# A fused graph layer and ternary feed-forward on one core: VectorE takes every sixth in-place scaling of a product bank while the neighbour sums run

## The chip, the core and the metric

The kernel runs on one core of one Trainium2 chip. The core has TensorE (PE, matrix products, results into eight PSUM banks), VectorE (DVE), ScalarE (ACT), GpSimd (POOL) and SyncE (SP, which only issues DMAs here). Each engine works through its own instructions strictly in order; they meet at semaphores. The metric is device time in microseconds of the core. The kernel before took 1811.42, 1826.8 and 1832.73 us in three runs, median 1826.8.

## The reference

6250 nodes with 512 features, 106,250 edges (50,000 each way and a loop per node). All that follows is in f32:

```python
x = x + gnn(_layernorm(x), src, dst, ...)
x = x + ffn(_layernorm(x)[None], w_gate, w_up, w_down)[0]

def gnn(x, src, dst, W_self, b_self, W_neigh, gamma, beta, alpha):
    agg = segment_sum(x[src], dst, 6250)
    neigh = agg / max(deg, 1)
    h = x @ W_self + b_self + neigh @ W_neigh
    h = layernorm(h) * gamma + beta
    return where(h >= 0, h, alpha * h) + x

def ffn(x, w_gate, w_up, w_down):          # 512 -> 1408 -> 512
    h = silu(x @ q(w_gate).T) * (x @ q(w_up).T)
    return h @ q(w_down).T                 # q: -1, 0 or 1 times the mean |w| of each 128 inputs of a row
```

What matters here is `q`: a weight is a ternary number times a scale that differs from one group of 128 inputs to the next.

## The kernel before

**Two parts.** The first part (to about 367 us) normalises x, writes a table x @ W_neigh to memory and makes the weights ternary. The second part, in which the change lies, walks through 49 blocks of 128 nodes. A block is a slot `t` of 18 ticks (`TICKS`), and every engine's program is written out by the same two loops, `for t in range(SLOTS): for k in range(TICKS)`, so an engine's order is the order of the ticks.

**The neighbour sums.** POOL gathers 18 tiles of 128 table rows for each block by indirect DMA (L832). PE multiplies them with one-hot matrices into the bank `agg_ps` in two bursts per slot, after ticks 8 and 17 (`sum_burst`, L987). VectorE makes the one-hot matrices of the next block (`one_hot`, L1382), counts edges from them (`count_edges`, L1391), and does the layer norm of the finished block as small pieces, one or two per tick (`norms`, L1565 to L1637). ScalarE does the wide pieces between (L1213, L1219, L1224, L1233). The result x1 is normalised again and split in a high and a low f16 half: `norm_x1` and `high_x1` on ScalarE, then `low_x1` on VectorE (L1549). Two DMA transposes (L684) turn the halves into `x1T`.

**The feed-forward.** It runs one chunk behind, in the same slots. Chunk 0 is one block, the other twelve are four blocks (512 columns, the last 490). Its products are transposed: 11 tiles of 128 hidden rows for gate (w = 0) and up (w = 1) with four groups of 128 inputs each, then four output tiles (`kind` "down") with 11 groups each. Per chunk that is 132 steps of two matmuls (L1088 the high half, L1089 the low half). All groups of one tile add up in one of six banks `f_ps0` to `f_ps5`. Since the groups have different scales, the bank is multiplied in place by the ratio of the scales between one group and the next, per partition. So the step that follows in a bank waits until some engine has multiplied it:

```python
if BY_VECTOR[before]:
    pe.wait_ge(v_scaled, NTH[before])      # L1047
else:
    pe.wait_ge(a_scaled, NTH[before])      # L1049
```

The six banks take turns, so that between two steps of one bank PE has up to five steps in other banks. There are 13 x 106 = 1378 such in-place products. Those of ScalarE are L1183, those of VectorE L1523. The last group of a tile is not scaled so: ScalarE takes the gate tile through silu (L1193), VectorE multiplies it with the up tile (L1531), ScalarE rounds it to f16 (L1208), VectorE takes the rest (L1544), and ScalarE takes out the down tiles (L1198).

**Who scales which.** L218 to L225 decide it. `SLOT_OF[s]` is the slot of step s; `SLOT_OF[s] < BLOCKS` means that neighbour sums still run. In the kernel before ScalarE has all products of those slots (to about 1687 us), and in the tail behind them VectorE has two of five.

The table of steps with their ticks (`AT`, L111 to L153) is worked out from fixed paces, and does not look at who scales.

Of the kernel before, what the change touches and what calls it, by code (L numbers as in the profile page):

```python
# [41 lines left out]
def build(nc, x, src, dst, W_self, b_self, W_neigh, gamma, beta, alpha, w_gate, w_up, w_down, out):  # L42
# [6 lines left out]
    BLOCKS = -(-N // P)  # L49
# [119 lines left out]
    SLOT_OF = {s: t for (t, k), steps in AT.items() for s in steps}  # L169
# [45 lines left out]
    def is_last(kind, g):  # L215
        return kind == "own" or g == GROUPS_OF[kind] - 1

    BY_VECTOR, NTH = {}, {}  # L218
    counts, products = [0, 0], 0
    for s, (c, kind, i, g, w, bank_of) in enumerate(FSTEPS):  # L220
        if not is_last(kind, g):
            by = False if SLOT_OF[s] < BLOCKS else products % 5 in (1, 3)
            products += 1
            counts[by] += 1
            BY_VECTOR[s], NTH[s] = by, counts[by]  # L225
# [1466 lines left out]
```

## Time and profile before

| | |
|---|---|
| median of three runs | 1826.8 us |
| the profiled execution | 1812.78 us (span 1811.0 us) |
| PE busy | 1515.5 us (84%) |
| VectorE busy | 1058.9 us (58%) |
| ScalarE busy | 1182.7 us (65%) |
| POOL busy | 969.2 us (54%) |
| mean granted clock of PE | 0.931 of full |

A matmul's row lasts longer than it holds up the next one: the ends of matmul rows are modelled and rows overlap, so the distance from start to start is PE's real pace, and "busy" is not peak. The same holds to a lesser degree for VectorE and ScalarE, whose rows overlap by some 0.07 us when they follow without a pause. An engine's idle time is put down to what came last before its next instruction; "remote" and "issue" mean that the profile has no event for it.

### The profile page before, as it was taken

The page shows a single profiled execution, that of the slowest core. Times are in us where ns is not written, and L with a number is a line of the kernel's source. Part 1 is how long each engine was busy: PE and PEld are TensorE (multiplying, and loading weights), DVE is VectorE, ACT ScalarE, POOL GpSimd, SP SyncE. Part 2 cuts the span into 40 slices and gives each one's busy share as a digit, 9 for nine tenths or more (in the row PEclk, how much of TensorE's full clock was granted, in tenths as well). Part 3 has the DMA queues.
Part 4 walks back from the last instruction along what each step waited for, and adds up shares of the span by engine and source line. Part 5 has one row for each costly group of instructions (what it writes and reads, how often), then busy time and mean ns, then how long its engine had stood idle before and what let it go on. Part 6 is the DMA issues. An engine that isn't in the chain of part 4 may idle for free.

```text
span 1811.0 us, 22718 instructions
## 1 busy us (share of the span) xinstructions
PE 1515.5 (84%) x6819; PEld 625.7 (35%) x6820; DVE 1058.9 (58%) x2254; ACT 1182.7 (65%) x2250; POOL 969.2 (54%) x944
## 2 busy tenths in 40 slices
PE   7999978967888889879797898788876877877897
PEld 3454423433332333323233333233332232332343
DVE  8888526544555665554664555547465455473866
ACT  5477300146676777858786686677775876877886
POOL 1623366655556656556675665566656547665000
PEclk9999999987998999989998999899998988998999
DMA  9779488975767777667676777576667657776101
GB/s 284 254 231 273 143 308 272 284 229 151 207 175 222 200 193 219 189 188 216 194 210 184 225 205 197 161 224 190 191 174 211 182 173 200 202 193 173 39 9 40
DMA packets 199788, 353.88 MB, mean 195 GB/s; under 512 B 92380, under 2 KB 94144, under 8 KB 199666
## 3 DMA queue, kind: packets, MB, share of 16 engines
q0 software_dynamic: 70560, 231.27, 44.7%
q1 hardware_dynamic: 129106, 121.15, 22.3%
q8 instruction: 56, 0.92, 0.2%
q14 instruction: 66, 0.54, 0.1%
HBM read 295.79 MB, written 39.62 MB: 185 GB/s over the span
## 4 chain that ended last, share of the span: by engine, by line
PE 62%; issue 12%; ACT 10%; DVE 5%; another core or an unknown queue 4%; DMA 3%; SPq 2%; DVEq 0%; ACTq 0%
PE f_ps L1088 18%; PE f_ps L1089 17%; PE f_ps L879 14%; PE agg_ps L987 10%; ACT f_ps L1183 6%; DMA x1T<-hsx 2%; PE side_ps L1030 1%; ACT acc L1193 1%; ACT hT L1208 1%; DVE acc L1531 1%; DVE nmr L1278 1%; DMA edges<-dst_pad 1%; PE agg_ps L875 1%; DMA node_table<-work 1%
## 5 line engine op out<-in xcount | busy, mean ns | idle before, releaser
L832 POOL DMA_INDIRECT rows<-node_table,idx x882 | 899.9, 1020 | 566.9 <-issue 257.9
L1183 ACT ACTIVATE f_ps<-f_ps,ratio 128x512 f32<-128x512 f32 (+2 forms) x1305 | 773.8, 658 | 344.1 <-PE f_ps L1089 166.6
L1088 PE MATMUL f_ps<-x1T,tern 128*128 128x512 f16 (+2 forms) x1144 | 431.5, 381 | 157.7 <-DMA x1T<-hsx 43.1
L1089 PE MATMUL f_ps<-x1T,tern 128*128 128x512 f16 (+2 forms) x1144 | 429.1, 379 | 3.0 <-issue 3.0
L987 PE MATMUL agg_ps<-rows,hot 128*64 128x512 f16 x2058 | 286.6, 416 | 15.1 <-issue 13.3
L1531 DVE SCALAR_TENSOR_TENSOR acc<-f_ps,scl,acc 128x512 f32<-128x512 f32 (+2 forms) x143 | 102.2, 716 | 297.7 <-PE f_ps L1089 177.8
L1088 PE MATMUL f_ps<-hT,tern 128*128 128x512 f16 (+2 forms) x572 | 220.9, 388 | 50.0 <-issue 23.7
L1088 PEld LDWEIGHTS f_ps<-x1T,tern 128*128 128x128 f16 x1144 | 113.4, 99 | 405.3 <-issue 174.6
L1089 PE MATMUL f_ps<-hT,tern 128*128 128x512 f16 (+2 forms) x572 | 219.3, 386 | 2.1 <-issue 2.1
L987 PEld LDWEIGHTS agg_ps<-rows,hot 128*64 128x64 f16 x2058 | 125.9, 119 | 178.8 <-issue 105.6
L1089 PEld LDWEIGHTS f_ps<-x1T,tern 128*128 128x128 f16 x1144 | 114.5, 100 | 93.1 <-issue 23.2
L1544 DVE TENSOR_TENSOR hT<-acc,hT 128x512 f16<-128x512 f32 (+2 forms) x143 | 93.3, 652 | 70.9 <-ACT hT L1208 58.2
L1193 ACT ACTIVATE acc<-f_ps,scl 128x512 f32<-128x512 f32 (+2 forms) x143 | 97.7, 683 | 42.8 <-PE f_ps L1089 24.3
L1391 DVE TENSOR_REDUCE degs<-hot 128x128 f16<-128x1408 f16 x49 | 124.5, 2541 | 0.0
L879 PE MATMUL f_ps<-wself,xj 128*128 128x512 f32 x208 | 119.6, 658 | 2.8 <-issue 1.7
L1088 PEld LDWEIGHTS f_ps<-hT,tern 128*128 128x128 f16 x572 | 58.0, 101 | 183.0 <-issue 72.1
L795 POOL TENSOR_TENSOR hsx<-hsx 128x512 f16<-128x512 f16 x33 | 39.1, 1187 | 111.5 <-DMA tern<-hsx 54.1
L1208 ACT ACTIVATE hT<-acc 128x512 f16<-128x512 f32 (+2 forms) x143 | 88.8, 621 | 7.1 <-DVE acc L1531 5.8
L1224 ACT ACTIVATE work<-x,nmn,rsn 128x512 f32<-128x512 f32 x49 | 40.2, 820 | 73.2 <-DVE nmn L1605 45.0
L1382 DVE TENSOR_TENSOR hot<-dstl,node_j 128x1408 f16<-128x1408 f16 x49 | 79.2, 1617 | 0.0
L1565 DVE SCALAR_TENSOR_TENSOR work<-agg_ps,inv,hsx 128x512 f32<-128x512 f32 x49 | 36.7, 748 | 68.7 <-PE agg_ps L987 58.7
L1089 PEld LDWEIGHTS f_ps<-hT,tern 128*128 128x128 f16 x572 | 58.3, 102 | 52.2 <-issue 15.7
(186 smaller groups left out, 1616.7 us busy)
## 6 DMA issues: line engine op xcount, KB each, us to landing
rows<-node_table,idx POOLq DMA_INDIRECT x882
hsx<-own_rows SPq DMA_DIRECT2D x49, 256.0 KB
hsx<-in_x SPq DMA_DIRECT2D x48, 256.0 KB
out_nodes<-work SPq DMA_DIRECT2D x48, 256.0 KB, 2.2
node_table<-work SPq DMA_DIRECT2D x30, 256.0 KB, 4.9
xj<-xnt_rows SPq DMA_DIRECT2D x26, 256.0 KB
acc<-own_rows SPq DMA_DIRECT2D x23, 256.0 KB
own_rows<-acc SPq DMA_DIRECT2D x23, 256.0 KB
```

Source lines behind the costliest of these rows:

```text
L832: pool.indirect_dma_start(out=rows[:, at, :], out_offset=None, in_=table[:, :], in_offset=bass.IndirectOffsetOnAxis(ap=of, axis=0)).then_i ...
L879: return pe.matmul(to[:, :], turned_rows[:, k, :], weight[:, k, :], start=(k == 0), stop=(k == KT - 1), skip_group_check=True)
L987: mm = pe.matmul(agg_ps[lo:lo + HN, :], hot[:, b % 2, i, lo:lo + HN], rows[:, row_at(b, tile_of(h, i)), part * D:(part + 1) * D], start=(p ...
L1088: pe.matmul(to, lhs, parts[0], start=g == 0, stop=False, skip_group_check=True)
L1089: pe.matmul(to, lhs, parts[1], start=False, stop=True, skip_group_check=True).then_inc(p_ff, 1)
L1183: act.activation(ps, ps, ACT.Copy, scale=ratio[:, w if up else 2, j:j + 1]).then_inc(a_scaled, 1)
L1193: act.activation(acc[:, 0, u % 2, 0:width], ps, ACT.Silu, scale=scl[:, 0, j:j + 1]).then_inc(a_silu, 1)
L1208: act.activation(hT[:, 0, f, 0:width], acc[:, 1, u % 2, 0:width], ACT.Copy).then_inc(a_hi, 1)
L1382: dve.tensor_tensor(by_half(hot[:, b % 2]), windows(b), by_half(node_j[:, None, :].broadcast_to((P, ROUNDS, P))), ALU.is_equal).then_inc(v ...
L1391: dve.tensor_reduce(degs[:, :], hot[:, b % 2].rearrange("p i m -> p m i"), AX.X, ALU.add).then_inc(v_degs, 1)
L1531: dve.scalar_tensor_tensor(out=acc[:, 1, u % 2, 0:width], in0=ps, scalar=scl[:, 1, j:j + 1], in1=acc[:, 0, u % 2, 0:width], op0=ALU.mult, ...
L1544: dve.tensor_tensor(hT[:, 1, f, 0:width], acc[:, 1, u % 2, 0:width], hT[:, 0, f, 0:width], ALU.subtract).then_inc(v_hlo, 1)
```

## The change

One line: in the slots in which neighbour sums run, VectorE takes the products whose number leaves 3 when divided by 6.

```diff
--- before.py
+++ after.py
@@ -219,7 +219,7 @@
     counts, products = [0, 0], 0
     for s, (c, kind, i, g, w, bank_of) in enumerate(FSTEPS):
         if not is_last(kind, g):
-            by = False if SLOT_OF[s] < BLOCKS else products % 5 in (1, 3)
+            by = products % 6 == 3 if SLOT_OF[s] < BLOCKS else products % 5 in (1, 3)
             products += 1
             counts[by] += 1
             BY_VECTOR[s], NTH[s] = by, counts[by]
```

By that table 199 products go from ScalarE to VectorE: 181 of 128 x 512 and 18 of 128 x 128 (chunk 0). ScalarE's L1183 falls from 1305 to 1106, VectorE's L1523 rises from 73 to 272. The tail's 73 are the same steps as before. PE's instructions, the DMAs and POOL's are the same; PE waits at 199 steps on another semaphore.

In both programs VectorE stands as follows at the end of block 24, the last one of chunk 6, whose x1T PE needs for its next chunk. Before:

```order
L1512 TENSOR_TENSOR work<-side_ps,x1 128x512
L1613 SCALAR_TENSOR_TENSOR work<-work,rsn,beta_b 128x512
L1531 SCALAR_TENSOR_TENSOR acc<-f_ps4,scl,acc 128x512
L1544 TENSOR_TENSOR hT<-acc,hT 128x512
L1382 TENSOR_TENSOR hot<-dstl,node_j 128x1408
L1549 SCALAR_TENSOR_TENSOR hsx<-work,hsx 128x512
L1391 TENSOR_REDUCE degs<-hot 128x128
L1624 SCALAR_TENSOR_TENSOR hsx<-work,neg_alpha,hsx 128x512
L1629 SCALAR_TENSOR_TENSOR x1<-work,hsx 128x512
```

and in the changed program:

```order
L1512 TENSOR_TENSOR work<-side_ps,x1 128x512
L1613 SCALAR_TENSOR_TENSOR work<-work,rsn,beta_b 128x512
L1531 SCALAR_TENSOR_TENSOR acc<-f_ps4,scl,acc 128x512
L1544 TENSOR_TENSOR hT<-acc,hT 128x512
L1382 TENSOR_TENSOR hot<-dstl,node_j 128x1408
L1523 TENSOR_SCALAR f_ps0<-f_ps0,ratio 128x512
L1549 SCALAR_TENSOR_TENSOR hsx<-work,hsx 128x512
L1391 TENSOR_REDUCE degs<-hot 128x128
L1624 SCALAR_TENSOR_TENSOR hsx<-work,neg_alpha,hsx 128x512
L1629 SCALAR_TENSOR_TENSOR x1<-work,hsx 128x512
```

A product of bank `f_ps0` now stands between the one-hot matrices and `low_x1` (L1549).

On ScalarE, around the `residual` (L1213) of slot 31, the program before reads:

```order
L1183 ACTIVATE f_ps2<-f_ps2,ratio 128x512
L1183 ACTIVATE f_ps3<-f_ps3,ratio 128x512
L1213 ACTIVATE hsx<-hsx,nmr,rstd1 128x512
L1183 ACTIVATE f_ps5<-f_ps5,ratio 128x512
L1183 ACTIVATE f_ps0<-f_ps0,ratio 128x512
L1183 ACTIVATE f_ps1<-f_ps1,ratio 128x512
L1183 ACTIVATE f_ps2<-f_ps2,ratio 128x512
L1183 ACTIVATE f_ps3<-f_ps3,ratio 128x512
L1224 ACTIVATE work<-x1,nmn,rsn 128x512
L1198 ACTIVATE yT<-f_ps5,scl 128x512
L1183 ACTIVATE f_ps0<-f_ps0,ratio 128x512
L1233 ACTIVATE hsx<-work 128x512
```

and the changed one:

```order
L1183 ACTIVATE f_ps2<-f_ps2,ratio 128x512
L1213 ACTIVATE hsx<-hsx,nmr,rstd1 128x512
L1183 ACTIVATE f_ps5<-f_ps5,ratio 128x512
L1183 ACTIVATE f_ps0<-f_ps0,ratio 128x512
L1183 ACTIVATE f_ps1<-f_ps1,ratio 128x512
L1183 ACTIVATE f_ps2<-f_ps2,ratio 128x512
L1183 ACTIVATE f_ps3<-f_ps3,ratio 128x512
L1224 ACTIVATE work<-x1,nmn,rsn 128x512
L1198 ACTIVATE yT<-f_ps5,scl 128x512
L1233 ACTIVATE hsx<-work 128x512
```

Two products are gone from this stretch: that of `f_ps3` ahead of the residual, and that of `f_ps0` between the down tile and `high_x1` (L1233).

## Rows read from the trace of the kernel before

**Rows 1.** Busy time by stretch: with neighbour sums, and the tail.
```profile
core 0: us, PE busy (x) PEld busy (x) DVE busy (x) ACT busy (x) POOL busy (x), PEclk, DMA share, GB/s
367.00:1687.00 1320.00, 1079.18 (x5238) 423.11 (x5237) 718.66 (x1533) 947.54 (x1666) 798.99 (x780) 0.92 0.68 194
1687.00:1811.00 124.00, 104.55 (x493) 47.66 (x491) 92.26 (x160) 92.59 (x157) 0.00 (x0) 0.96 0.09 28
```

**Rows 2.** The page's chain that ended last, its lines.
```profile
PE f_ps L1088 18%; PE f_ps L1089 17%; PE f_ps L879 14%; PE agg_ps L987 10%; ACT f_ps L1183 6%; DMA x1T<-hsx 2%; PE side_ps L1030 1%; ACT acc L1193 1%; ACT hT L1208 1%; DVE acc L1531 1%; DVE nmr L1278 1%; DMA edges<-dst_pad 1%; PE agg_ps L875 1%; DMA node_table<-work 1%
```

**Rows 3.** PE's waits over the whole span: us in total, times, longest.
```profile
PE f_ps L1088 <- ACT f_ps L1183: 63.9, 69, 5.1
PE f_ps L1088 <- DMA x1T<-hsx: 43.1, 9, 8.1
...
PE f_ps L1088 <- DVE acc L1531: 13.1, 15, 1.9
...
PE f_ps L1088 <- DVE f_ps L1523: 0.9, 3, 0.4
```

**Rows 4.** ScalarE's products L1183: durations, its idle time, who waited for it.
```profile
L1183 ACT ACTIVATE f_ps<-f_ps,ratio x1305: 324/666/828, 367.5 to 1798.2; 128x512 f32<-128x512 f32 x163, 128x128 f32<-128x128 f32 x16, 128x490 f32<-128x490 f32 x8
its engine sat idle before it (us, times) until:
  PE f_ps L1089: 166.6, 147
  remote: 99.0, 44
  issue: 51.1, 31
...
  PEld f_ps L1088: 168.7, 230
```

**Rows 5.** Timeline of ScalarE and PE where PE waits on each product.
```profile
811.59 6.46 ACT L1183 ACTIVATE f_ps<-f_ps,ratio 128x512 f32<-128x512 f32 x11
...
814.63 0.39 PE L1088 MATMUL f_ps<-x1T,tern 128*128 128x512 f16 x1
...
815.21 0.39 PE L1088 MATMUL f_ps<-x1T,tern 128*128 128x512 f16 x1
...
818.71 0.66 ACT L1183 ACTIVATE f_ps<-f_ps,ratio 128x512 f32<-128x512 f32 x1 [0.66 <-PE f_ps L1089]
```

**Rows 6.** Timeline of PE where no wait holds it: two steps.
```profile
1452.00 0.38 PE L1088 MATMUL f_ps<-x1T,tern 128*128 128x512 f16 x1
1452.22 0.38 PE L1089 MATMUL f_ps<-x1T,tern 128*128 128x512 f16 x1
1452.43 0.38 PE L1088 MATMUL f_ps<-x1T,tern 128*128 128x512 f16 x1
```

**Rows 7.** VectorE's products L1523 in the tail, and one on its timeline.
```profile
L1523 DVE TENSOR_SCALAR f_ps<-f_ps,ratio x73: 724/736/761, 1687.0 to 1796.4; 128x490 f32<-128x490 f32 x42, 128x512 f32<-128x512 f32 x31
...
1715.56 0.75 DVE L1523 TENSOR_SCALAR f_ps<-f_ps,ratio 128x512 f32<-128x512 f32 x1
1716.22 0.68 DVE L1544 TENSOR_TENSOR hT<-acc,hT 128x512 f16<-128x512 f32 x1
```

**Rows 8.** VectorE's timeline at the end of block 24.
```profile
1015.69 0.75 DVE L1531 SCALAR_TENSOR_TENSOR acc<-f_ps,scl,acc 128x512 f32<-128x512 f32 x1 [2.13 <-PE f_ps L879]
...
1016.96 1.62 DVE L1382 TENSOR_TENSOR hot<-dstl,node_j 128x1408 f16<-128x1408 f16 x1
1018.50 0.68 DVE L1549 SCALAR_TENSOR_TENSOR hsx<-work,hsx 128x512 f16<-128x512 f32 x1
1019.10 2.50 DVE L1391 TENSOR_REDUCE degs<-hot 128x128 f16<-128x1408 f16 x1
...
1023.01 0.69 DVE L1634 BATCH_NORM_STATS2 st<-x 128x6 f32<-128x512 f32 x1
```

**Rows 9.** VectorE's L1531, who waited for it.
```profile
  PEld f_ps L1088: 23.5, 21
```

**Rows 10.** Two stretches of 25 us; the column before the last two is the granted clock.
```profile
1375.00:1400.00 25.00, 13.59 (x51) 4.83 (x49) 17.14 (x37) 9.11 (x14) 18.14 (x18) 0.73 0.76 215
...
1425.00:1450.00 25.00, 20.59 (x97) 6.15 (x97) 11.60 (x24) 20.72 (x36) 15.17 (x16) 1.00 0.70 200
```

**Rows 11.** PE's timeline inside the first of them.
```profile
1387.83 0.59 PE L1088 MATMUL f_ps<-x1T,tern 128*128 128x512 f16 x1 [5.56 <-DMA x1T<-hsx]
1388.20 0.63 PE L1089 MATMUL f_ps<-x1T,tern 128*128 128x512 f16 x1
```

## Prediction

> **What bounds the kernel now.** I read the busy times by stretch first. From 367 to 1687 us, where all 199 moved products lie, PE is busy 1079 of 1320 us (82%), ScalarE 948 (72%), VectorE 719 (54%) [rows 1]. No engine is full, so what counts is who waits for whom and when. The chain that ended last is mostly PE's own matmuls; ScalarE's in-place products L1183 hold 6% of the span in it, which is 0.06 x 1811 = 109 us [rows 2]. PE's waits say the same from the other side: it stood 63.9 us in 69 waits for L1183, against 43.1 us for x1T and 13.1 us for VectorE's L1531 [rows 3]. Its weight loads, which run ahead of the matmuls, waited 230 times for L1183 [rows 4]. The timeline shows what such a stretch looks like. From 811.59 us ScalarE makes 11 products in 6.46 us without a pause, 0.59 us each, and PE starts a step each 0.58 us (814.63, 815.21) [rows 5]. Where nothing holds PE, it starts one each 0.43 us (1452.00, 1452.43) [rows 6]. So ScalarE is slower per step than PE, and is the bound whenever a run of plain steps is longer than what the six banks can buffer. The neighbour bursts, in which no product is made, let it catch up again.
>
> But ScalarE is not always the late one. Before L1183 it idled 166.6 us for PE's products, and 99.0 and 51.1 us for reasons without an event [rows 4]. At 818.71, right behind the stretch above, it waits 0.66 us for PE [rows 5]. Such waits the change can't touch.
>
> **What the change takes from ScalarE.** 181 wide products at 0.59 us [rows 5] and 18 narrow ones at about 0.32 us (the shortest L1183 took 0.324 us [rows 4]): 107 + 6 = 113 us. Its 948 us fall to 835, 63% of the stretch.
>
> **What that gives PE.** A price from below: the chain's 109 us of L1183 shrink by the share that is moved, 199 of 1305 or 15%: 17 us. A price from above: in a stretch that ScalarE bounds, six steps now cost it 5 x 0.59 = 2.95 us, 0.49 per step, against PE's 0.43. Of the excess of 0.16 us per step, 0.10 goes, 62%. Of the 63.9 us of waits [rows 3] that is 40 us. I take 28, the middle, since I can't say which waits are of this kind: the longest of them (5.1 us) is surely no matter of 0.16 us steps.
>
> **What VectorE pays.** The same operation took 736 ns in the tail, and the next one started 0.66 us behind it (1715.56, 1716.22) [rows 7]: 181 x 0.66 + 18 x 0.3 = 125 us. VectorE goes from 719 to 844 us, 64% of the stretch: equal to ScalarE, and still no bound by its mean. [...]
>
> **Where VectorE is late.** This is the main cost. VectorE is in order, and a product waits for what stands ahead of it. The bad place is from the one-hot matrices to the statistics of x1: at block 24 it ran from 1016.96 to 1023.70 without an idle of weight, with single rows of 1.62 and 2.50 us [rows 8]. By the order of the changed program 45 of the 199 products stand directly behind one of these rows (8 behind L1382, 7 behind L1391, 10 behind L1624, 12 behind L1629, 8 behind L1634). PE, if nothing else holds it, is back at the bank after five other steps, 5 x 0.43 = 2.15 us [rows 6]. A product made somewhere during the 2.50 us row waits 1.25 us on average, is multiplied in 0.74 and is ready at 2.0 us: just in time. Made at the row's start it is ready at 3.24, which is 1.1 us late. So the price is between 0 (PE is busy with a burst, or waits anyway) and 45 x 1.1 = 50 us. I take a third, 16 us: PE's neighbour bursts and its other waits lie in some of these places, and the average product is in time.
>
> **What is queued behind a moved product.** VectorE now also waits for PE in front of each of them, and its other work waits behind. That work has cover: L1531 as it is stands idle for PE most of the time (2.13 us at 1015.69 [rows 8]), so a product of 0.66 us ahead of it mostly fills a pause. Where it doesn't, PE pays: it waited for L1531 in 15 matmuls and 21 weight loads [rows 3, 9]. From 0 to 21 x 0.66 = 14 us; I take 5, since more than half of the pauses swallow it whole.
>
> **x1T at a chunk's start.** PE waits for it at 9 of 12 chunks, 43.1 us [rows 3]. Its last link but one is L1549, and at block 24 that started in the row behind L1382, with no idle between [rows 8]. The changed order puts a product exactly there: 0.66 us later, 1:1. Not all chunks have one. From 0 to 12 x 0.66 = 8; I take 2. ScalarE's `high_x1`, which comes ahead of it, is earlier with a lighter queue; I count nothing for that.
>
> **The sum.** -28 + 16 + 5 + 2 = -5 us. Against the profiled execution's own 1812.8 us that is 1808. But that execution is a fast one: the median is 14 us above it. From the median the sum gives 1822. I forecast the middle, 1815 us, no measurable change.
>
> **Rivals.** One percent (18 us) is about what a measurement of this kernel can tell from no change.
>
> *ScalarE relieved, VectorE in time.* For it: the tail, where VectorE takes two of five and PE waited for L1523 only 0.9 us [rows 3]; the upper price of 40 us; silu's L1193 and the down tiles come forward in the same queue. The late products then cost little, 5 us. A gain on top is the clock. After a wait of 5.56 us PE's next two matmuls started 0.37 us apart instead of 0.22, and that stretch had a mean clock of 0.73 against 1.00 in another [rows 6, 10, 11]. [...] Time: -40 + 5 + 2 = -33, 1780 from the profiled execution and 1794 from the median, so 1787. Against: ScalarE's 317 us of idle time ahead of L1183 [rows 4] say that it is often PE's product that is late.
>
> *VectorE late.* The other side. The place is the 6.7 us from L1382 to L1634. If the 45 products are 1.1 us late each, and L1531 pays in full: -28 + 50 + 14 + 3 = +39, and 1852 to 1866; with the gain's upper price +27. It decides against the change from a mean lateness of (18 + 28 - 7) / 45 = 0.87 us on. For it: each moved product makes VectorE itself later for the next, and a PE that is no longer held by ScalarE comes back to the bank sooner. Against: average product just in time. The likely size is +28, counted from the middle of the two times before (1820): 1848.
>
> *It changes nothing because both engines wait for PE.* If most of the 63.9 us are waits in which ScalarE itself waited for a product, the gain is the 17 us of the chain or less, and the late products cost the same. This ends within 1% and is part of the forecast.
>
> **How the numbers follow.** The terms lie near each other with opposite signs, so the forecast within 1% has 0.42, of which 0.12 is the last rival. The relief outweighs by more than 1% with 0.35: both its prices are measured waits. VectorE's lateness outweighs with 0.23: it needs two doubtful terms near their upper ends. The forecast's own range is 15 us to either side, 1800 to 1830. The full range reaches to the first rival's 1787, a little beyond for a larger gain from the clock, and to the likely size of the second: 1785 to 1848.
>
> **What would show it.** Right: L1523 has 272 rows, ScalarE is busy some 110 us less and VectorE some 135 us more (by rows that overlap); PE's waits for L1183 fall from 63.9 us to about 35, and in their place there are waits for L1523 of 10 to 25 us, most behind L1391, L1624 and L1629; stretches of plain steps run at 0.49 us each. Waits for x1T stay at 40 to 47 us. Wrong upwards: waits for L1523 or L1531 above 50 us. Wrong downwards: waits for L1183 below 25 us and a mean clock above 0.94. Quite wrong: L1523 takes well over 0.75 us beside ScalarE's rows on the banks.

## The result, and the profile after

| | median, 19 runs each | span of the profiled execution | granted clock |
|---|---|---|---|
| before | 1817.3 us (1797.2 to 1834.5) | 1811.0 us | 0.931 |
| after | 1826.8 us (1810.4 to 1843.1) | 1841.3 us | 0.918 |

The ratio is 1.007, 95% interval 1.004 to 1.010: the change costs 10 us by the medians and 13 by the ratio. Here and below a ratio goes only by the runs within 1.5% of the fastest of their kernel, which leaves out more of the 19 to 29 runs of the kernel before than of those of a version, so it can differ from the quotient of the medians of all runs; where that bears on a reading, both are given. The forecast was 5 us of gain, "no measurable change", 1815 us. The time lies in its range, but the loss is real and on the other side. The profiled execution of after lies near the top of its runs, 16 us above their median. So of its 30 us over the profile of before less than half are the change, and small differences of single rows are weak evidence.

What each engine does is as forecast. The page's busy times (us, share of the span, instructions):

```profile
PE 1506.7 (82%) x6819; PEld 646.1 (35%) x6820; DVE 1175.4 (64%) x2453; ACT 1078.0 (59%) x2051; POOL 961.8 (52%) x944
```

In before, VectorE (DVE) had 1058.9 us and ScalarE (ACT) 1182.7 us: +117 and -105 us, against +125 and -113 in the prediction's working. By stretch (busy us of each engine; the column before the last two is the granted clock; to set beside [rows 1]):

```profile
367.00:1687.00 1320.00, 1041.92 (x5097) 430.78 (x5095) 820.47 (x1695) 814.76 (x1419) 785.52 (x773) 0.90 0.67 193
```

Both engines stand at 62% now. PE got through 5097 matmuls in the 1320 us in place of 5238, at a mean clock of 0.90 in place of 0.92. Its waits over the span (us in total, times, longest; to set beside [rows 3]):

```profile
PE f_ps L1088 <- ACT f_ps L1183: 73.6, 59, 7.6
PE f_ps L1088 <- issue: 59.4, 58, 8.2
PE f_ps L1088 <- DMA x1T<-hsx: 36.9, 9, 6.0
PE side_ps L1030 <- issue: 36.3, 15, 4.3
PE f_ps L1088 <- DVE f_ps L1523: 19.3, 16, 2.6
PE f_ps L1088 <- DVE acc L1531: 16.4, 13, 3.8
```

There are fewer waits for ScalarE's products (69, now 59), but they are not shorter in sum: 63.9, now 73.6 us. New are 19.3 us for VectorE's products. These sums are too low, since some waits of either kind stand under "issue" or another name. Counted from the records instead (gaps of PE over 0.15 us, from 367 us on, that end 0.04 to 0.16 us behind the end of a row of VectorE, ScalarE or GpSimd), 99.5 us end with a product of ScalarE in before and 88.0 in after, and 30.0 us in after with one of VectorE. In the second profile of the changed kernel, which is told of below, these are 63.9 and 37.9 us. So two executions of one kernel differ here by more than the change does. The page's chain (shares of the span by line, to set beside [rows 2]) has less of L1183, 4% for 6%, which is 35 us less, and in its place L1523, L1391 and L1382, none of which stood among the lines shown of before:

```profile
PE f_ps L1088 16%; PE f_ps L1089 16%; PE f_ps L879 13%; PE agg_ps L987 10%; ACT f_ps L1183 4%; DMA x1T<-hsx 2%; DVE f_ps L1523 1%; PE side_ps L1030 1%; DVE acc L1531 1%; DMA edges<-dst_pad 1%; DVE degs L1391 1%; DVE hot L1382 1%; ACT acc L1193 1%; SPq L684 1%
```

Where the relief of ScalarE went shows in the idle time ahead of its products, L1183 of after (to set beside [rows 4]):

```profile
L1183 ACT ACTIVATE f_ps<-f_ps,ratio x1106: 322/662/792, 372.1 to 1828.5; 128x512 f32<-128x512 f32 x160, 128x128 f32<-128x128 f32 x15, 128x490 f32<-128x490 f32 x10
its engine sat idle before it (us, times) until:
  PE f_ps L1089: 219.6, 172
  issue: 100.9, 50
  remote: 98.3, 36
```

It stood 219.6 us for PE (before 166.6) and 100.9 us without an event (51.1): 103 us more, which is nearly all of the 105 us that were taken from it. In the code a product on ScalarE waits for PE's step and nothing else, so ScalarE was given time and spent it ahead of products that PE had not made yet.

And the prediction's bad place exists. VectorE's timeline at the end of a stage of after, then PE's (start, us, engine, line; in brackets the idle time before):

```profile
947.24 2.56 DVE L1391 TENSOR_REDUCE degs<-hot 128x128 f16<-128x1408 f16 x1
949.72 0.74 DVE L1624 SCALAR_TENSOR_TENSOR hsx<-work,neg_alpha,hsx 128x512 f32<-128x512 f32 x1
950.38 0.68 DVE L1544 TENSOR_TENSOR hT<-acc,hT 128x512 f16<-128x512 f32 x1
950.98 0.68 DVE L1629 SCALAR_TENSOR_TENSOR x<-work,hsx 128x512 f32<-128x512 f32 x1
951.59 0.75 DVE L1523 TENSOR_SCALAR f_ps<-f_ps,ratio 128x512 f32<-128x512 f32 x1
```

```profile
950.26 0.38 PE L1089 MATMUL f_ps<-hT,tern 128*128 128x512 f16 x1
952.39 0.39 PE L1088 MATMUL f_ps<-hT,tern 128*128 128x512 f16 x1 [1.75 <-DVE f_ps L1523]
```

PE comes back to the bank at 950.6 us, VectorE is still two rows away from it, and PE stands 1.75 us. By the records there are twelve gaps over 1.2 us that end with such a product (the view names it for seven of them), and eleven have L1391 among the four VectorE rows ahead of the product. In the second profile it is nine of eleven.

A second kind of wait had no place in the prediction at all. L1030 turns a finished output tile back; its next one waits until VectorE has added the last (L1512). Another stage of after, VectorE and PE:

```profile
1261.38 2.52 DVE L1391 TENSOR_REDUCE degs<-hot 128x128 f16<-128x1408 f16 x1
1263.82 0.74 DVE L1531 SCALAR_TENSOR_TENSOR acc<-f_ps,scl,acc 128x512 f32<-128x512 f32 x1
1264.47 0.74 DVE L1624 SCALAR_TENSOR_TENSOR hsx<-work,neg_alpha,hsx 128x512 f32<-128x512 f32 x1
1265.13 0.75 DVE L1523 TENSOR_SCALAR f_ps<-f_ps,ratio 128x512 f32<-128x512 f32 x1
1265.80 0.68 DVE L1512 TENSOR_TENSOR work<-side_ps,x 128x512 f32<-128x512 f32 x1
```

```profile
1261.88 0.38 PE L1089 MATMUL f_ps<-x1T,tern 128*128 128x512 f16 x1
1266.58 0.87 PE L1030 MATMUL side_ps<-identf,yT 128*128 128x128 f32 x3 [4.32 <-issue]
```

The view calls the releaser "issue", but PE starts 0.10 us after L1512's end at 1266.48. Taken together from the records (gaps over 0.3 us ahead of L1030 that end with L1512): 13 gaps, 25.1 us in before and 34.9 us in after. In each of them PE starts 0.10 us after L1512's end.

### The profile page after: what moved, and what is told of

Same layout as the page of the kernel before. It is cut to its first block, busy times and chain, and to the rows that moved or that the text cites. A ratio compares the mean times of both kernels' runs of the same rounds, so it can differ in the third digit from the quotient of the medians.

```text
span 1841.3 us, 22718 instructions
## 1 busy us (share of the span) xinstructions
PE 1506.7 (82%) x6819; PEld 646.1 (35%) x6820; DVE 1175.4 (64%) x2453; ACT 1078.0 (59%) x2051; POOL 961.8 (52%) x944
## 4 chain that ended last, share of the span: by engine, by line
PE 57%; issue 13%; DVE 8%; ACT 8%; another core or an unknown queue 6%; DMA 4%; SPq 3%; DVEq 0%; ACTq 0%
PE f_ps L1088 16%; PE f_ps L1089 16%; PE f_ps L879 13%; PE agg_ps L987 10%; ACT f_ps L1183 4%; DMA x1T<-hsx 2%; DVE f_ps L1523 1%; PE side_ps L1030 1%; DVE acc L1531 1%; DMA edges<-dst_pad 1%; DVE degs L1391 1%; DVE hot L1382 1%; ACT acc L1193 1%; SPq L684 1%
## 5 line engine op out<-in xcount | busy, mean ns | idle before, releaser
L1183 ACT ACTIVATE f_ps<-f_ps,ratio 128x512 f32<-128x512 f32 (+2 forms) x1106 | 661.8, 646 | 436.1 <-PE f_ps L1089 219.6
L1088 PE MATMUL f_ps<-x1T,tern 128*128 128x512 f16 (+2 forms) x1144 | 435.4, 385 | 149.7 <-issue 43.8
L1089 PE MATMUL f_ps<-x1T,tern 128*128 128x512 f16 (+2 forms) x1144 | 434.1, 384 | 7.4 <-issue 7.3
L1523 DVE TENSOR_SCALAR f_ps<-f_ps,ratio 128x512 f32<-128x512 f32 (+2 forms) x272 | 196.6, 724 | 259.3 <-PE f_ps L1089 178.1
L1088 PE MATMUL f_ps<-hT,tern 128*128 128x512 f16 (+2 forms) x572 | 222.7, 392 | 72.3 <-ACT f_ps L1183 45.4
L1088 PEld LDWEIGHTS f_ps<-x1T,tern 128*128 128x128 f16 x1144 | 115.6, 101 | 363.5 <-issue 149.0
L1089 PE MATMUL f_ps<-hT,tern 128*128 128x512 f16 (+2 forms) x572 | 221.5, 390 | 5.4 <-issue 5.2
L1531 DVE SCALAR_TENSOR_TENSOR acc<-f_ps,scl,acc 128x512 f32<-128x512 f32 (+2 forms) x143 | 102.1, 715 | 148.3 <-PE f_ps L1089 60.9
L1089 PEld LDWEIGHTS f_ps<-x1T,tern 128*128 128x128 f16 x1144 | 115.8, 101 | 114.0 <-issue 36.0
L1391 DVE TENSOR_REDUCE degs<-hot 128x128 f16<-128x1408 f16 x49 | 124.4, 2539 | 0.0
L1088 PEld LDWEIGHTS f_ps<-hT,tern 128*128 128x128 f16 x572 | 58.7, 103 | 182.6 <-ACT f_ps L1183 76.7
L1089 PEld LDWEIGHTS f_ps<-hT,tern 128*128 128x128 f16 x572 | 58.8, 103 | 69.8 <-issue 26.6
L1382 DVE TENSOR_TENSOR hot<-dstl,node_j 128x1408 f16<-128x1408 f16 x49 | 79.2, 1617 | 0.0
```

The lines of the kernel that those rows point to most:

```text
L1088: pe.matmul(to, lhs, parts[0], start=g == 0, stop=False, skip_group_check=True)
L1089: pe.matmul(to, lhs, parts[1], start=False, stop=True, skip_group_check=True).then_inc(p_ff, 1)
L1183: act.activation(ps, ps, ACT.Copy, scale=ratio[:, w if up else 2, j:j + 1]).then_inc(a_scaled, 1)
L1382: dve.tensor_tensor(by_half(hot[:, b % 2]), windows(b), by_half(node_j[:, None, :].broadcast_to((P, ROUNDS, P))), ALU.is_equal).then_inc(v ...
L1391: dve.tensor_reduce(degs[:, :], hot[:, b % 2].rearrange("p i m -> p m i"), AX.X, ALU.add).then_inc(v_degs, 1)
L1523: dve.tensor_scalar(ps, ps, ratio[:, w if up else 2, j:j + 1], None, ALU.mult).then_inc(v_scaled, 1)
```

## The experiments

Two theories stood at the start. **A**: the relief of ScalarE is real, and products that come late behind VectorE's long rows eat it. **B**: ScalarE's products wait for PE anyway, so there is little relief to have. **C** came with them: what costs is not the moved product's own lateness but all the other work of VectorE behind it. Every group of runs has its own runs of the kernel before on the same chip: medians of 1811.9, 1815.4 and 1811.2 us for the first three groups, 1841.8 and 1840.7 us on the two slower chips of the last two. So times are compared inside a group, and ratios across groups. A difference in us is the ratio's, times 1812 to 1840 us, unless it is said to be of the medians. In code `...` stands for lines that are not shown.

### The relief alone

```
+if SLOT_OF[s] < BLOCKS and products % 6 == 3:
+    UNSCALED.add(s)          # no engine scales it, PE does not wait for it
+    ...
```

> The kernel before, but the 199 products that the change moves are scaled by nobody and TensorE doesn't wait for them (this part of the computation is left out). It is the relief alone. Theory A (ScalarE's queue holds TensorE, and late products on VectorE eat the gain up): 20 to 40 us faster than before. Theory B (where TensorE waits for ScalarE, ScalarE itself is waiting for a product, so a shorter queue frees little): at most 10 us faster. Theory C (VectorE's other work is delayed by the added load and waits, the relief is real): 20 to 40 us faster, as A.

1781.5 us, ratio 0.985 (0.979 to 0.991): 27 us below the kernel before, 30 by the medians. The prediction had 28 for this term. B falls. It is six runs, and the interval reaches from -16 to -38 us.

### VectorE's load alone

```
+if s in SIXTH:
+    ...                      # waits for the dummy before it, and for nothing else
+    dve.bn_stats(st_d[:, :], gamma_b[:, 0:width]).then_inc(v_load, 1)
```

> The kernel before, with all products on ScalarE, and at the 199 places in VectorE's order an added batch-norm statistic of 128 x 512 (about 0.69 us, or of 128 x 128) over gamma into a tile of its own, which waits for nothing that is late. It is the load alone: some 125 us more on VectorE. Theory A: up to 5 us slower (only L1531, L1549 and the like are later). Theory B: up to 10 us slower. Theory C: 10 to 25 us slower.

1825.8 us, ratio 1.012 (1.007 to 1.017): 22 us above, but 14 by the medians of all runs. Nothing here is late for a product, nothing new is waited for; 199 instructions (128 us of VectorE in a kernel where it is busy 58%) cost 22 us, 0.11 us each (14 us and 0.07 by the medians). The prediction's terms for this were 5 + 2. The dummies are a little lighter than the products, whose 199 added rows take 143 us in after.

### VectorE's waits alone

```
+if s in SIXTH:
+    dve.wait_ge(p_ff, s + 1)
```

> The kernel before, with all products on ScalarE, and at the 199 places VectorE waits for TensorE's step as it does in the change, but works nothing. It is the order alone: VectorE can't run ahead of TensorE there. Theories A and B: within 5 us of before, since VectorE has idle time to catch up. Theory C: 5 to 15 us slower.

1793.6 us, ratio 0.992 (0.987 to 0.996): 15 us *below* the kernel before. No theory had that. The next group asked whether holding VectorE back is a gain as such:

> The kernel before (ScalarE scales every product), with VectorE made to wait for TensorE's semaphore of every in-place product of the main stage, some 1300 places in place of the 199 of the earlier kernel with waits only, which came out 15 us faster. If holding VectorE's row back in step with TensorE is itself a gain, this gains more: 15 to 30 us below the kernel before. If the earlier gain came from a few places alone or is chance, it is between -10 and +5. If VectorE's own row has little to spare (theory C), each wait delays what is queued behind it and the time is 10 to 40 us above.

1818.8 us, ratio 1.008 (1.003 to 1.012): with the wait at each of ScalarE's in-place products the kernel is slower (3 us by the medians of all runs). So it isn't. What does go with the gain is the granted clock, which every execution lists. The 12 runs of the kernel with waits only had a mean of 0.9325, the 23 of the kernel before beside them 0.9270. A straight line through those 23 runs falls by 16.5 us for each 0.01 of clock, so 9 of the 15 us go with the clock. A line through its own 12 runs is steeper, and at a clock of 0.926, just below the lowest of these runs, both lines stand at 1813.6 us. So by the one line 9 of the 15 us and by the other all of them go with a higher clock. Whether the clock makes the time or the time the clock, and why it is higher here, the runs don't say.

### The place of the products

```
-by = products % 6 == 3
+if TICK_OF[s] not in range(10, 15):     # late_place: in range(10, 15)
+    chosen += 1
+    by = chosen % 9 in (2, 6)           # late_place: chosen % 3 != 0
```

> The change with 198 products on VectorE, but none of them in ticks 10 to 14 of a slot, where VectorE works through the one-hot matrices, the edge count and the end of the norm (there two of nine of the others are taken). Theory A: VectorE is in time for nearly all, so 15 to 30 us faster than before. Theory B: within 8 us of before. Theory C: as the change itself, 5 to 15 us slower than before.

198 products, 1795.4 us, ratio 0.994 (0.990 to 0.998): 11 us below the kernel before, 17 by the medians.

> 204 wide products go to VectorE, as many as in the change, but all of them in the five ticks (10 to 14) of each stage in which VectorE has its own long pieces (the one_hot and count_edges pieces of 1.6 to 2.5 us and the low_x1 work). Theory A (what costs is a product that stands late behind a long piece of VectorE's row): 30 to 50 us above the kernel before, with PE's waits for VectorE's products at 40 to 70 us in place of 19. Theory C (what costs is the added VectorE time itself, by what is queued behind it, wherever it stands): +5 to +20 us, as the change itself, and waits for VectorE's products below 30 us. No effect of place: within 5 us of the change itself in this same call.

204 products, 1897.5 us, ratio 1.052 (1.045 to 1.059): 94 us above (82 by the medians), far beyond the 50 us that A had as its upper end. The same number of products is worth -11 or +94 us by where they stand. The change itself, run again beside it:

> The changed kernel itself, as the measure that the three others of this call are held against on the same chip. Both theories expect its first ratio again: 1.007, between 1.004 and 1.010, so 7 to 18 us above the kernel before.

1824.5 us, ratio 1.005 (1.001 to 1.010), +10 us. PE's waits in the kernel with products in ticks 10 to 14:

```profile
PE f_ps L1095 <- issue: 67.9, 78, 4.8
PE f_ps L1095 <- ACT f_ps L1190: 65.6, 66, 5.7
PE f_ps L1095 <- DMA x1T<-hsx: 53.5, 10, 7.8
PE side_ps L1037 <- issue: 43.8, 13, 7.9
PE f_ps L1095 <- DVE f_ps L1530: 43.5, 39, 3.0
```

(Line numbers are higher by a few: L1095, L1190, L1530 and L1037 are L1088, L1183, L1523 and L1030.) By the view VectorE's products account for 43.5 of 94 us, counted from the records for 59. So there is more than their own lateness, and two kernels with load alone, at the same places, tell how much:

> The kernel before with an idle VectorE statistics instruction of 128x512 put in at the places where the kernel with spared ticks (no product in ticks 10 to 14) has its products; ScalarE still scales everything and VectorE waits for nothing new. The same load at the change's own places gave +22 us. Theory A (only what stands in the crowded ticks delays anyone): -5 to +5 us. Theory C (the load costs wherever it stands): +15 to +22 us; the gain of the spared-tick kernel would then be due to lateness alone.

1818.0 us, ratio 1.003 (0.998 to 1.008): +6 us.

> The kernel before with 204 idle statistics instructions on VectorE, all in ticks 10 to 14, at the places of the kernel that came out 94 us (to 5.2%) slower with products there; ScalarE scales everything, nothing new is waited for. If those 94 us are late products, the load alone costs +10 to +35 us here. If they are the work queued behind (one_hot, count_edges, low_x1 and the next products of the row), it costs +60 to +95.

1855.1 us, ratio 1.024 (1.016 to 1.031): +43 us, between the two expectations. In ticks 10 to 14 a statistics instruction that nobody waits for costs 43 / 204 = 0.21 us, elsewhere 6 / 198 = 0.03 us. Of the change's own 199 places 48 lie in ticks 10 to 14 (counted from the kernel's table), and at these two prices load alone at its places should cost 48 x 0.21 + 151 x 0.03 = 15 us; it measured 22 by the ratio and 14 by the medians. If the costs add, 43 of the 94 us are work queued behind. The other 51, and what the relief gave, are then PE's waits for late products and VectorE's own new waits for PE together; no run parts these two.

### The change without PE's wait for VectorE

```
+if s in UNSCALED:                       # scaled by nobody
+    dve.wait_ge(p_ff, s + 1)
+    ...
+    dve.bn_stats(st_d[:, :], gamma_b[:, 0:width]).then_inc(v_load, 1)
```

> At the change's 199 places nobody scales the product and TensorE doesn't wait for it; VectorE waits for TensorE's semaphore as in the change and then does an idle statistics instruction of 128x512 (645 ns, the scaling took 726 to 761) that nobody waits for. It is the change without one thing: TensorE's wait for VectorE's result. What it leaves out: a sixth of the scalings. Lateness theory (TensorE's 25 waits for late products on VectorE, 27 us in the second look at the change, are what turns the gain into a loss): 15 to 30 us below the change, so 5 to 20 us below the kernel before. Load theory (what stands behind the added VectorE work costs it all): within 8 us of the kernel before or above it.

1809.8 us, ratio 1.002 (0.998 to 1.006). The load theory's case: with ScalarE relieved and PE never waiting for VectorE's result, the 27 us of gain are gone already. From the relief alone (0.985) to here it is 1.7%, 30 us (29 by the medians; with both intervals 17 to 43): that is what VectorE's 199 waits for PE and its load cost together, beside the relief. The change lies 0.3 to 0.5% above this (6 to 9 us, with some 11 us of uncertainty): that is what the late products add, together with the 14 us of VectorE's time by which the products are heavier than the dummies.

### Where the queued work holds PE

I divided the stretch with neighbour sums into the stages' ticks by the plan's own order and added up, over its 49 stages, the time that each tick took and PE's gaps over 0.15 us in it (worked out from the records; us in total / of it PE idle):

```
                         ticks 7, 8      ticks 9, 10     ticks 13 to 16   all 18 ticks
before                  369.4 / 100.3   107.5 /  20.3   193.8 /  33.5   1318.5 / 238.0
relief alone            337.7 /  81.5   114.1 /  23.2   222.5 /  59.1   1323.0 / 251.1
load alone              327.9 /  76.1   112.4 /  22.2   195.1 /  34.1   1327.7 / 251.7
waits alone             354.1 /  95.7   136.6 /  41.1   199.3 /  35.3   1320.3 / 243.6
without PE's wait       349.7 /  93.4   136.2 /  35.5   209.6 /  45.8   1340.8 / 268.3
after                   363.2 / 102.6   135.9 /  38.3   218.1 /  57.5   1345.3 / 276.2
after, second profile   349.0 /  96.6   143.0 /  40.4   220.6 /  57.8   1341.4 / 268.3
no product in 10-14     308.6 /  63.7   151.1 /  51.4   206.3 /  44.8   1303.9 / 236.5
all in 10-14            348.6 /  88.6   113.6 /  22.4   290.8 /  99.6   1408.1 / 308.7
load in 10-14           350.8 /  86.8   105.6 /  16.6   254.8 /  80.5   1368.5 / 270.3
```

Ticks 7 and 8 are where ScalarE has its two rows of the norm besides its products: 28% of the stretch and 42% of PE's idle time in it, neighbour bursts included. The change gains 6 to 20 us there. It loses 28 to 36 us in ticks 9 and 10 and 24 to 27 in ticks 13 to 16. The last lie behind L1382 and L1391 in VectorE's order. The rows are single executions, though, and no map of causes: the relief alone also has 222.5 us in ticks 13 to 16, with no work added to VectorE, and load alone at the change's places has no longer ticks 13 to 16 at all.

With load alone in ticks 10 to 14, PE's gaps in ticks 13 to 16 sort by what ended just before them (us in before, with load): ScalarE's products 4.4 and 24.4, the output sum L1512 19.2 and 34.6, the gate product L1531 5.8 and 11.8, VectorE's L1503 3.5 and 7.1. The largest increase comes round a corner: ScalarE's row holds waits for VectorE, so VectorE's delay can reach PE as a wait for ScalarE. In the change itself this corner does not show in these ticks. There the gaps behind ScalarE's products fall to 0.2 us, those behind VectorE's own products are 21.3 us, and those behind L1512 27.7.

### Products where ScalarE is crowded

The table asks for products in ticks 4 to 8 and nowhere else.

```
-if TICK_OF[s] not in range(10, 15):     # slack_place
+if TICK_OF[s] in range(4, 9):           # hot_few: range(7, 9)
     chosen += 1
-    by = chosen % 9 in (2, 6)
+    by = chosen % 2 == 1
```

> A version meant to beat both: every second product of ticks 4 to 8, some 200 in all, goes to VectorE and none elsewhere. In the kernel before 83 of the some 143 us that TensorE loses to ScalarE's products lie in these five ticks, 67 of them in ticks 7 and 8, where ScalarE also has its two pieces of the layer norm. If relief is worth most where ScalarE is crowded and a late product is rare there (13 us of the 43 us of waits for VectorE's products lay in ticks 4 to 8 in the change): 20 to 40 us below the kernel before. If the saving only depends on how many are moved: -10 to -17, as with the ticks 10 to 14 spared. If VectorE's own norm work in these ticks makes the products late: 0 to +20.

187 products: 1795.4 us, ratio 0.994 (0.990 to 0.998), -10 us (16 by the medians). Not the 20 to 40 I had for it, and no more than the 198 products outside ticks 10 to 14 gave (-11): the side that goes by the count fits.

> As the kernel with every second product of ticks 4 to 8, but only of ticks 7 and 8, some 80 products. If these two ticks hold the worth of the relief (67 of some 143 us of TensorE's loss to ScalarE's products): 10 to 25 us below the kernel before with under half of the added VectorE work. If the relief only goes by the count: -5 to -8 us.

71 products: 1797.5 us, ratio 0.995 (0.991 to 1.000), -8 us (14 by the medians), for little over a third of the products. Its interval reaches from 0 to -16 us, so the two sides of its expectation can't be told apart. In the kernel with 187, PE's waits for ScalarE's products have more than halved:

```profile
PE f_ps L1095 <- issue: 56.2, 74, 3.0
PE f_ps L1095 <- DMA x1T<-hsx: 49.2, 11, 7.4
PE side_ps L1037 <- issue: 32.4, 15, 3.9
PE f_ps L1095 <- ACT f_ps L1190: 28.3, 38, 5.0
PE f_ps L1095 <- DVE acc L1538: 26.0, 16, 4.1
```

28.3 us for 63.9 in before, yet the kernel is 10 us faster, not 35: the gate product (L1538 here) takes 26.0 us for 13.1, and VectorE's products, among the rows left out, 16.7.

### Is it the output sum?

Of the chains behind VectorE's row one can be removed: VectorE adds the output tile one tick after its transposes, ahead of L1382 and L1391, not three ticks after.

```
 ADD_TICK[t + (k + 3) // TICKS, (k + 3) % TICKS] = FIRST[c] + j   # before: sum and store; now the store alone
+SUM_TICK[t, k + 1] = FIRST[c] + j                                # VectorE's sum
```

> The kernel before with one thing changed: VectorE adds a turned-back output tile (the sum into the output rows, 128x512, some 0.67 us) one tick after TensorE's transposes of it in place of three, so ahead of the one_hot and count_edges pieces, not behind them. In the trace of before, TensorE's next transposes stood still until that sum had ended, 13 times for 25.1 us in all. If that is a wait of its own that a shorter VectorE row would give back: the idle time ahead of the transposes falls from 25 to under 8 us and the time by 10 to 22 us. If other work is late at the same place anyway: within 5 us of the kernel before.

1844.0 us beside 1841.8 by the medians, 2 us above; the ratio is 0.996 (0.992 to 1.001), 7 us below. No gap ahead of the transposes ends with the sum any more (25.1 us before); the time didn't move by what can be told. The waits have moved:

```profile
PE f_ps L1089 <- ACT f_ps L1184: 91.6, 93, 4.3
PE f_ps L1089 <- issue: 83.5, 74, 5.0
```

And VectorE now waits in front of the sum (L1513 here), for the store of the tile two before, which leaves from the buffer it writes:

```profile
its engine sat idle before it (us, times) until:
  remote: 31.6, 7
```

In before that was 8.7 us in 2 waits.

> The change with the same earlier sum. In the change the 13 waits of TensorE's transposes took 34.8 us in place of 25.1, in the kernel with idle load in ticks 10 to 14 39.3, with products there 43.8. If this chain is a main carrier of the +22 us that the added VectorE work costs: the change gains more from the earlier sum than the kernel before does, by 5 to 12 us, and comes out 5 to 15 us below the kernel before. If the cost is carried by the other chains (v_h, ScalarE's queue behind it, the granted clock): it gains as much as the kernel before does, within 4 us.

1847.9 us, ratio 1.014 (1.010 to 1.018), worse than the change by itself (1.005 and 1.007), which neither side of the expectation had. By the medians it is 6 us above the kernel before (1841.8), no worse than the change. So the two measures disagree here, and all that stands is that the earlier sum gained nothing in the changed kernel. PE waits 32.8 us for VectorE's products here (19.3 and 27.3 in the two profiles of the change).

> Every second product of ticks 4 to 8 on VectorE (16 us below the kernel before by itself) and the earlier sum. If the two gains are of different waits they add: 26 to 38 us below the kernel before. If they share TensorE's slack: 16 to 22.

1823.3 us, ratio 0.989 (0.984 to 0.994): 20 us below the kernel before, the best of the versions that compute everything. To take VectorE's new wait away the store was moved as well:

```
-ADD_TICK[t + (k + 3) // TICKS, (k + 3) % TICKS] = FIRST[c] + j
+ADD_TICK[t, k + 2] = FIRST[c] + j       # the store
+SUM_TICK[t, k + 1] = FIRST[c] + j       # VectorE's sum
```

> The kernel with the earlier sum, and SyncE's store of the same tile moved from three ticks to two behind the transposes. With the sum alone moved, TensorE's 25 us of waits ahead of the output transposes went, but VectorE then stood 31.6 us in 7 waits ahead of the sum (8.7 in 2 before), for the store of the tile two before, whose buffer it writes. If that new wait ate the gain: VectorE's wait ahead of the sum falls to under 12 us and the time is 8 to 20 us below the kernel before. If TensorE's wait was covered by other late work: again within 5 us of the kernel before, with more waits for the gate product and ScalarE's products in its place.

1840.8 us, ratio 1.000 (0.995 to 1.006). The wait for the store stayed (27.1 us in 7), so the edit did not do what it was for. PE's gaps ahead of the transposes are gone and its waits for ScalarE's products stand at 96.8 us in 89.

> The change with the earlier sum and the earlier store. If the output sum's chain carries a good part of what the added VectorE work costs, this gains 5 to 12 us more over the change than the same edit gains over the kernel before, and ends at or below it. If not, it ends 5 to 15 us above the kernel before less that kernel's own gain.

1842.0 us, ratio 1.002 (0.997 to 1.006). That is 0.3 to 0.5% better than the change; with both intervals it can't be told from nothing.

> Every second product of ticks 4 to 8 on VectorE, the earlier sum and the earlier store. With the sum alone this was 1.1% (20 us) below the kernel before. If VectorE's wait for the store matters: 26 to 38 us below. If not: 15 to 24 us.

1826.8 us, ratio 0.992 (0.988 to 0.996). The three versions with products in ticks 4 to 8 (0.994, 0.989, 0.992) can't be told apart; all three are below the kernel before. 25 us of PE's waits were removed and gave nothing back in the kernel before. The theory that this one chain carries the cost has no support from these runs.

## Why the prediction was wrong

**The relief, -28: right in size, in part by luck.** Measured alone it is -27 (-16 to -38). The 28 was the middle of two prices, 17 and 40, and the upper one was worked out from the view's 63.9 us of waits, where the records have 99.5. "PE's waits for L1183 fall to about 35" did not happen: 73.6 us in one profile of the change, 55.0 us in 49 waits in the other. The mechanism shows: where ScalarE makes eight or more wide products without a pause, PE starts a step each 0.53 us in before (25 such stretches) and each 0.46 us in after (9 stretches), against a forecast of 0.49. The gain exists as long as VectorE isn't loaded.

**Late products, +16: right in kind and place, too high in size.** Waits for L1523 were forecast at 10 to 25 us, "most behind L1391, L1624 and L1629"; by the view they came to 19.3 us in 16, and 27.3 us in 25 in the second profile, by the records to 30.0 and 37.9. But a wait isn't its length in time: what PE's wait for VectorE costs, from the kernel without it, is 6 to 9 us, half of the 16 (though 16 lies within its uncertainty of 11).

**What is queued behind a moved product, +5, and x1T, +2: this step failed.** The prediction said "I take 5, since more than half of the pauses swallow it whole", with 14 us as the upper bound, and 8 for x1T. The step is about VectorE's waits for PE in front of the moved products and about the work behind them. Both together, beside the relief, measure +30 (17 to 43; 29 by the medians), and the load alone, on the kernel before, +22 (13 to 30; 14 by the medians): above the 7 by either measure, and the 30 above the 22 of both upper bounds. What failed is the overlap, "mostly fills a pause". Ahead of L1531 VectorE idled for PE in before

```profile
L1531 DVE SCALAR_TENSOR_TENSOR acc<-f_ps,scl,acc x143: 332/750/754, 380.8 to 1781.0; 128x512 f32<-128x512 f32 x121, 128x128 f32<-128x128 f32 x11, 128x490 f32<-128x490 f32 x11
its engine sat idle before it (us, times) until:
  PE f_ps L1089: 177.8, 56
```

and in after

```profile
L1531 DVE SCALAR_TENSOR_TENSOR acc<-f_ps,scl,acc x143: 339/751/759, 385.4 to 1811.3; 128x512 f32<-128x512 f32 x121, 128x128 f32<-128x128 f32 x11, 128x490 f32<-128x490 f32 x11
its engine sat idle before it (us, times) until:
  PE f_ps L1089: 60.9, 39
...
who waited for it (us, times):
  PEld f_ps L1088: 26.5, 25
  PE f_ps L1088: 16.4, 13
  ACT hT L1208: 9.2, 10
```

and ahead of the products themselves

```profile
L1523 DVE TENSOR_SCALAR f_ps<-f_ps,ratio x272: 326/752/760, 374.4 to 1826.7; 128x512 f32<-128x512 f32 x106, 128x490 f32<-128x490 f32 x21, 128x128 f32<-128x128 f32 x9
its engine sat idle before it (us, times) until:
  PE f_ps L1089: 178.1, 95
```

The pause did not fill up so much as move forward: most of it now stands ahead of the moved products, where VectorE waits for PE, and the product comes after it. For the one row that the step looked at the price was right all the same, since PE waited for L1531 only 3.3 us more (6.2 in the second profile). But the bound was made from L1531 only. VectorE's row also holds the output sum (25.1 to 34.9 us of PE's gaps) and everything that ScalarE waits for (its wait for L1531 rose from 5.8 to 9.2 us), and behind ScalarE's wait stand products that PE needs. x1T alone was well priced: 43.1, now 36.9 us (45.6 in the second profile).

**The sum.** From the kernel before to the change in steps it is -27 (relief), +30 (waits and load beside it), +6 to +9 (late products): +9 to +12, which is the measured +10 to +13 but for rounding, because the steps lead to it. The parts measured each by itself do not add up so. Relief -27, load +22 and waits -15 make -20, where the three in one kernel came to +4. The 24 us between are more than the 18 that the four intervals, added in squares, allow, and by the medians it is 33. So the parts act on each other: a load behind a wait, or either of them beside the relief, costs more than alone. Which it is stays open, since no version with waits and load but without the relief was run. In the prediction's own sum the step stood at 7. With 30 and the other terms as they were it gives -28 + 16 + 30 = +18, and with the late products at 6 to 9 it gives +8 to +11.

**The clock, no term at all.** The prediction took the granted clock only as a gain in the first rival, and for it let the full range reach from 1787 down to 1785. No run shows that gain as a term of its own: with the relief alone the mean clock was 0.9280 over its six runs, against 0.9270 over the 23 of the kernel before beside them, and at 16.5 us for each 0.01 that goes with 2 of the 27 us. In the change the clock fell: from 0.92 to 0.90 in the stretch of the profiled executions, and in the mean of the second group's runs from 0.9263 to 0.9230. The runs of the kernel before in that group lie on a line with 18.9 us for 0.01, so 6 of the change's 10 us there go with the clock. The kernel with the longest idle time of PE in the table (308.7 us) also has the lowest clock, 0.9125 in the mean of its runs against 0.9263 beside it, which by the same line, drawn out below the 0.922 where its runs end, goes with 26 of its 94 us. Which came first, idle time or clock, the runs don't separate.

**The rivals.** "ScalarE relieved, VectorE in time" (1787) describes what a version with other places does (-10 to -20 us). "VectorE late" had +28 to +39; its sign and its engine were right, its size was two to four times too large, and its mechanism (late products) was the smaller part. "Both engines wait for PE" was wrong as a theory of the relief and right about where ScalarE's freed time goes (103 us of 105).

**The product's own duration.** In after the same operation took 752 ns on VectorE and 662 ns on ScalarE, by the medians of L1523 and L1183. By these the moved products take at most 0.09 x 199 = 18 us more engine time, an estimate; the kernel with ticks 10 to 14 spared pays that too and is 11 us faster than before. It didn't decide the case.

**What stays open.** Which of the chains behind VectorE's row carries the 30 us, and how waits and load act together. The output sum seemed the plainest chain and its removal gave nothing that can be told, in both kernels; in the kernel before its place was taken by waits for ScalarE's products (63.9, with it 91.6 and 96.8 us), in the change by waits for VectorE's (32.8), but VectorE's wait for the store came in with it, so even this doesn't settle it. Also open: what makes ticks 9 and 10 longer by 28 to 44 us in the change and with ticks 10 to 14 spared, and by 29 us with waits alone; and why waits alone come with a higher clock. Most of the added idle time in ticks 9 and 10 is no wait for a row: PE's gaps there that no row of VectorE, ScalarE or GpSimd ends (by the count of above) are 9.4 us in before, 25.3 in the change and 25.5 with waits alone. Some stand ahead of L1089, which waits for no semaphore. The view's sum for them is 1.5 to 5.5 us in the kernels where VectorE waits for PE no more often than before, and 8.9 to 19.5 us where it does (waits alone 14.7), except for the products in ticks 10 to 14 (5.5). So gaps of PE that are no late product go with VectorE's waits for PE, and what makes them no run shows.

## What to carry to other kernels

Idle time of an engine is no cover for work that is put there unless everything behind it in its queue can bear to be late. Price an added instruction by a dummy at its places, with the wait in front of it: here 199 dummies alone, on an engine 58% busy, cost 14 to 22 us, and with their waits beside the relief some 30. The price goes by the place, 0.03 us each in one part of a stage and 0.21 us in another. So when load is moved to balance two engines, choose the places and not only the share: the same number of products gave 11 us outside the taker's crowded ticks, cost 10 to 13 spread evenly, and cost 94 inside them. A wait that a profile shows on the critical engine, even 25 us of it in one place, is not a gain until its removal has been timed.

## What the hardware showed that was not expected

The granted clock differs from execution to execution of one kernel and goes with a good part of the spread: over 23 runs of the kernel before on one chip it lay between 0.918 and 0.940 and the time between 1827 and 1790 us, with a correlation of -0.83. A kernel that differs by 199 waits alone had 0.0055 more clock in the mean and 15 us less time. For differences under 1% the clock belongs beside the time. And chips differ by more than the change, as far as one group of runs on each can show: the medians of the kernel before were 1811 to 1817 us on some and 1841 to 1842 us on two others.
